# The root of a pass's layer normalization on ScalarE instead of GpSimd, and its last steps two substeps later

## The diff under test

In pass 3 ScalarE takes sqrt(var + eps) (`ln_std`, at substep 12 of a slot), and VectorE takes the reciprocal and multiplies it with d^-1/2. GpSimd's two operations and VectorE's Newton step (four operations) remain in pass 2 only. The scale and bias step moves from substep 11 of the slot to 13, the ReLU from 15 to 17, and the subtraction from 16 to 18. As a slot is 14 substeps, 17 and 18 are substeps 3 and 4 of the next group's slot; ScalarE copies that group's product at 3 (ahead of the ReLU, in the order of the code) and scales at 5.

```diff
--- before.py
+++ after.py
@@ -270,9 +270,10 @@
         PASS_SILU = places({1: 8, 2: 7})
         PASS_SCALE = places({3: 5})
         PASS_STATS = places({2: 8, 3: 8})
-        PASS_AFFINE = places({2: 11, 3: 11})
-        PASS_HI = places({1: 8, 2: 15, 3: 15})
-        PASS_LO = places({1: 9, 2: 16, 3: 16})
+        PASS_STD = places({3: 12})
+        PASS_AFFINE = places({2: 11, 3: 13})
+        PASS_HI = places({1: 8, 2: 15, 3: 17})
+        PASS_LO = places({1: 9, 2: 16, 3: 18})
 
 
 
@@ -385,15 +386,14 @@
                     pool.wait_ge(h_ready, i - 1)
                 first_norm(i)
 
-            for sweep in (2, 3):
-                for q in range(NQ):
-                    n = LN_BEFORE[sweep] + q
-                    pool.wait_ge(mv_ready, n + 1)
-                    pool.tensor_tensor(std[:, :], mv[:, :, 1], eps_sb[:, :].to_broadcast([P, GB]), ALU.add)\
-                        .then_inc(std_ready, 1)
-                    pool.wait_ge(std_ready, n + 1)
-                    pool.tensor_tensor(rstd[:, :], std[:, :], minus_half[:, :].to_broadcast([P, GB]), ALU.pow)\
-                        .then_inc(rstd_ready, 1)
+            for q in range(NQ):
+                n = LN_BEFORE[2] + q
+                pool.wait_ge(mv_ready, n + 1)
+                pool.tensor_tensor(std[:, :], mv[:, :, 1], eps_sb[:, :].to_broadcast([P, GB]), ALU.add)\
+                    .then_inc(std_ready, 1)
+                pool.wait_ge(std_ready, n + 1)
+                pool.tensor_tensor(rstd[:, :], std[:, :], minus_half[:, :].to_broadcast([P, GB]), ALU.pow)\
+                    .then_inc(rstd_ready, 1)
 
         @block.scalar
         def _(act):
@@ -416,8 +416,8 @@
                 act.wait_ge(mv0_ready, chain_n(i) + 1)
                 act.activation(std0[:, blocks], mv0[:, blocks, 1], ACT.Sqrt, bias=eps_sb[:, 0:1]).then_inc(std0_ready, 1)
 
-            def ln_std(q):
-                n = LN_BEFORE[0] + q
+            def ln_std(sweep, q):
+                n = LN_BEFORE[sweep] + q
                 act.wait_ge(mv_ready, n + 1)
                 act.activation(std[:, :], mv[:, :, 1], ACT.Sqrt, bias=eps_sb[:, 0:1]).then_inc(std_ready, 1)
 
@@ -492,7 +492,7 @@
                 if n in DRAIN and runs[DRAIN[n][0]][2] == 0:
                     copy_partial(*DRAIN[n])
                 if n in STD:
-                    ln_std(STD[n])
+                    ln_std(0, STD[n])
                 if n in RELU:
                     ln_relu(0, RELU[n])
                 if n == DSQ[1]:
@@ -519,6 +519,8 @@
                     silu(*PASS_SILU[n])
                 if n in PASS_SCALE:
                     scale_z(*PASS_SCALE[n])
+                if n in PASS_STD:
+                    ln_std(*PASS_STD[n])
                 if n in PASS_HI:
                     sweep, q = PASS_HI[n]
                     if sweep == 1:
@@ -615,11 +617,15 @@
 
             def ln_affine(sweep, q):
                 n = LN_BEFORE[sweep] + q
-                if sweep == 0:
+                if sweep != 2:
                     dve.wait_ge(std_ready, n + 1)
                     dve.reciprocal(rstd[:, :], std[:, :]).then_inc(rstd_ready, 1)
                     dve.wait_ge(rstd_ready, n + 1)
-                    dve.tensor_copy(lnscale[:, :], rstd[:, :]).then_inc(lnscale_ready, 1)
+                    if sweep == 0:
+                        dve.tensor_copy(lnscale[:, :], rstd[:, :]).then_inc(lnscale_ready, 1)
+                    else:
+                        dve.tensor_tensor(lnscale[:, :], rstd[:, :], d_isqrt[:, GB * q:GB * q + GB], ALU.mult)\
+                           .then_inc(lnscale_ready, 1)
                 else:
 
                     m = 3 * (n - LN_BEFORE[2])
```

## The computation

```python
x = x + L0(relu(layernorm(x)));  x = x + L1(relu(layernorm(x)))
x = x + L2(relu(layernorm(x)));  x = x + L3(relu(layernorm(x)))

layernorm(x) = (x - mean) / sqrt(var + 1e-5)              # over 128 features
L0(h) = (adj / rowsum) @ h @ W_in + (adj.T / colsum) @ h @ W_out
L1(h): x1 = swish(adj @ h @ W + b);  return swish(adj @ x1 @ W + b)
L2(h) = relu(norm(adj + I) @ h @ W + b)                   # norm: d^-1/2 on both sides
L3(h) = relu(norm(adj + I) @ (h @ W) + b)                 # d = rowsum(adj + I)
```

## The kernel as it stood

| what | value |
|---|---|
| time, median of 3 runs | 1113.02 us (1112.81 to 1114.36) |
| the profiled execution, its own time | 1112.82 us |
| its span in the profile | 1111.0 us |
| granted TensorE clock, mean | 0.999 of full speed |
| PE busy | 1094.4 us (99%) |
| DVE busy | 1045.5 us (94%) |
| ACT busy | 918.9 us (83%) |
| POOL busy | 57.4 us (5%) |
| HBM traffic | 367 GB/s over the span |
| chain that ended last | PE 83%, DVE 14%, ACT 1%, POOL 1% |

### One profiled run, no edit

One profiled execution on the slowest core, in us unless ns is written; L12 is line 12 of the kernel. 1 busy time (PEld: TensorE's weight loads), 2 busy tenths in 40 slices (PEclk: granted clock), 3 DMA queues, 4 the chain that ended last, 5 costly groups with the idle time before them and its releaser, 6 DMA issues.

```text
span 1111.0 us, 14659 instructions
## 1 busy us (share of the span) xinstructions
PE 1094.4 (99%) x4992; PEld 908.3 (82%) x4992; DVE 1045.5 (94%) x1443; ACT 918.9 (83%) x1304; POOL 57.4 (5%) x46
## 2 busy tenths in 40 slices
PE   6999999999999999999999999999999999999998
PEld 5888888888888888888888888888887877878886
DVE  7899998999999999989989899999989999999997
ACT  7899998798788688888787788888888988887774
POOL 2000000000000000000000021121111121110000
PEclk9999999999999999999999999999999999999999
DMA  9999999999998999999999999999999999999992
GB/s 344 409 409 407 403 399 359 355 397 409 364 373 310 357 409 409 409 390 356 353 377 399 373 348 361 368 353 372 359 383 329 389 349 344 378 371 401 354 366 107
DMA packets 113834, 408.35 MB, mean 368 GB/s; under 512 B 12640, under 2 KB 13920, under 8 KB 113760
## 3 DMA queue, kind: packets, MB, share of 16 engines
q1 hardware_dynamic: 113760, 407.42, 96.7%
HBM read 405.27 MB, written 2.10 MB: 367 GB/s over the span
## 4 chain that ended last, share of the span: by engine, by line
PE 83%; DVE 14%; ACT 1%; issue 1%; POOL 1%; DMA 1%; SPq 0%; ACTq 0%
PE bank L800 53%; PE bank L804 27%; DVE a_lo L551 11%; PE bank L821 3%; DVE stats L609 1%; DMA raw<-in_adj_t_dram 1%; DVE x_sb L699 0%; DVE zt L690 0%; DVE h_lo L602 0%; POOL std L392 0%; PE bank L811 0%; DVE raw L545 0%; ACT a_hi L412 0%; DVE mv L613 0%; POOL act_raw L378 0%
## 5 line engine op out<-in xcount | busy, mean ns | idle before, releaser
L551 DVE TENSOR_TENSOR a_lo<-raw,a_hi 128x1024 fp32r<-128x1024 f32 x560 | 657.4, 1218 | 31.9 <-ACT a_hi L410 14.0
L800 PE MATMUL bank<-a_hi,h_hi 128*128 128x512 f32 x1400 | 436.5, 393 | 9.0 <-ACT a_hi L412 9.0
L410 ACT ACTIVATE a_hi<-raw 128x1024 fp32r<-128x1024 f32 x368 | 379.4, 1056 | 73.3 <-PE bank L804 64.9
L804 PE MATMUL bank<-a_lo,h_hi 128*128 128x512 f32 x1400 | 433.3, 391 | 3.3 <-DVE a_lo L551 3.2
L800 PE MATMUL bank<-a_hi,h_lo 128*128 128x512 f32 x1400 | 432.2, 390 | 0.0
L804 PEld LDWEIGHTS bank<-a_lo,h_hi 128*128 128x128 f32 x1400 | 262.2, 188 | 62.4 <-DVE a_lo L551 8.1
L800 PEld LDWEIGHTS bank<-a_hi,h_hi 128*128 128x128 f32 x1400 | 260.0, 188 | 60.6 <-issue 9.0
L800 PEld LDWEIGHTS bank<-a_hi,h_lo 128*128 128x128 f32 x1400 | 263.4, 188 | 55.4
L412 ACT ACTIVATE a_hi<-raw 128x1024 fp32r<-128x1024 f32 x192 | 201.8, 1054 | 23.3 <-PE bank L804 10.4
L551 DVE TENSOR_TENSOR a_lo<-acc,a_hi 128x1024 fp32r<-128x1024 f32 x144 | 170.7, 1217 | 6.0 <-ACT a_hi L410 4.4
L410 ACT ACTIVATE a_hi<-acc 128x1024 fp32r<-128x1024 f32 x144 | 147.6, 1059 | 24.6 <-PE bank L804 23.4
(11 more groups left out here) (77 smaller groups left out, 410.8 us busy)
## 6 DMA issues: line engine op xcount, KB each, us to landing
raw<-in_adj_t_dram SPq DMA_DIRECT2D x496, 512.0 KB, 6.7
acc<-in_adj_t_dram SPq DMA_DIRECT2D x144, 512.0 KB, 6.2
raw<-in_adj_dram SPq DMA_DIRECT2D x128, 512.0 KB, 7.9
out_dram<-x_sb SPq DMA_DIRECT2D x7, 256.0 KB, 5.1
x_sb<-in_x_dram SPq DMA_DIRECT2D x3, 512.0 KB, 9.1
x_sb<-in_x_dram SPq DMA_DIRECT2D x2, 256.0 KB, 3.1
out_dram<-x_sb SPq DMA_DIRECT2D x2, 128.0 KB, 1.7
w_sb<-in_L_gnn_W_dram SPq DMA_DIRECT2D x3, 64.0 KB, 9.0
```

What stands on the lines that cost most here:

```text
L410: act.activation(sub_hi_of(n), sub_raw(n), ACT.Copy).then_inc(sub_hi, 1)
L551: dve.tensor_tensor(sub_lo_of(n), sub_raw(n), sub_hi_of(n).bitcast(F32), ALU.subtract).then_inc(sub_lo, 1)
L800: pe.matmul(bank[half][:, :], weights, hi_a[:, half * GW:(half + 1) * GW], start=start and weights is hi_w, stop=False)
L804: last = pe.matmul(bank[half][:, :], hi_w, lo_a[:, half * GW:(half + 1) * GW], start=False, stop=stop)
```

## Forecast, written ahead of the run

The prediction took VectorE to bound pass 3. Savings of 1.4 us in small operations and 1.2 us of waiting for GpSimd, with the moved steps at zero, gave 1113.0 - 2.6 = 1110.4 us, range 1107.8 to 1113.4 us.

## Measured

New time over old: 0.9973, so close to no change.

The changed kernel took 1109.84 us (median of 12 runs, 1109.53 to 1111.13), the kernel before 1112.78 us (12 runs). The ratio is 0.9973, with a 95% interval of 0.9966 to 0.9981: 2.1 to 3.8 us faster.

A forecast was written before the change was run, and what follows sets the result against it.

The forecast's parts named there:

- the forecast's sum of 2.6 us: Pass 3: 1.4 us of smaller VectorE operations and 1.2 us of waiting for GpSimd, taken off 1113.0 us.
- VectorE is the limit, so what it is spared comes off the end: Pass 3, eight groups: VectorE, busy 29.79 of 30 us, sets the pace, so its savings shorten the kernel nearly whole.
- A reciprocal and a product instead of the four-operation Newton step save 0.17 us a group, 1.4 us in eight: VectorE before the bias factor in pass 3: 0.51 us becomes 0.34 us in each group.
- The wait for GpSimd's power, 1.2 us once in the pass, goes: VectorE in pass 3 no longer waits for GpSimd's power: 1.2 us saved, once.
- Moving the last steps by two substeps is worth nothing by itself: Pass 3, affine step, ReLU and subtraction two substeps later: effect taken as zero, slight lean to filling a 0.46 us stall.
- a stall that the shift might lengthen or fill: Pass 3, 0.46 us on the chain before the next bias step; effect taken as zero, slight lean to filling.
- The root fits into ScalarE's slack: Pass 3: a 128x4 root on ScalarE, at most 0.48 us, within its over 4 us to spare in 30.
- The way to slower: Pass 3: ReLU and scaling delay ScalarE's splits, VectorE loses 6.4 us in all, 1116.8 us; slower by over 0.2%: chance 0.11.

## Afterwards

### Why the prediction was right

The forecast was 1110.4 us, between 1107.8 and 1113.4 us; 1109.84 us were measured.

The main cause: with the root on ScalarE, VectorE, which paces pass 3 (29.79 of 30 us busy before and after), is spared the wait for GpSimd and part of its small operations, and nothing else became the limit. Its stretch from the first to the last of pass 3's eight bias steps (one in each group) fell from 145.0 to 142.5 us, by 2.5 us, of the 2.9 us by which the medians differ (1112.78 to 1109.84 us). Of these 2.5 us the wait is 1.3 us, and the smaller operations 1.2 us: six of the seven intervals became 0.12 to 0.18 us shorter, and the one with the wait 1.45 us. So the forecast's sum of 2.6 us fits what the traces show of the change, 2.5 us. The other 0.4 us lie inside the interval of 2.1 to 3.8 us and weren't traced to anything; the two profiled executions differ by 0.65 us at the first bias step of that pass (821.94 and 821.29 us), ahead of anything that was changed.

- *VectorE is the limit, so what it is spared comes off the end.* Right. VectorE has no idle time of over 0.1 us between these bias steps after the change, and before it only the 1.18 us of the wait. TensorE, which takes over the chain in the eighth group, did so 3.13 us earlier after the change; less the 0.65 us with which the two profiled executions already began the pass, that is the whole 2.48 us. TensorE was busy 29.88 of 30 us after the change, so it is likely to be the next limit; its ends are modelled, and no run tested that.
- *A reciprocal and a product instead of the four-operation Newton step save 0.17 us a group, 1.4 us in eight.* Nearly right: 0.51 us became 0.32 us, and a group without a wait became 0.18 us shorter. But only seven groups count, some 1.2 us, since in the eighth the chain is TensorE's by then.
- *The wait for GpSimd's power, 1.2 us once in the pass, goes.* Right in size: the group that had it became 1.45 us shorter, 0.18 us of it the smaller operations, so the wait cost 1.27 us. Behind it lay more than the prediction saw. It looked like one slow operation, but it is in all three traces in which VectorE needs GpSimd's result in pass 3 (two of the kernel before, one with its last steps moved), always once and with 1.18 us idle, in the second or the fifth group. GpSimd's tiny add, 1.09 us as a rule, was held for 3.96 us until VectorE's unbroken run of subtractions had ended. With the steps moved by two substeps, and so five subtractions to run instead of three, the held add took 6.64 us, and it ended each time within 0.1 us of the last subtraction. An ordinary add ends so after the first: one began at 826.90 us and ended at 827.99 us, 0.06 us after the subtraction beside it. The Trainium skill's page "SBUF — State Buffer" (section "SBUF: two separate sides") says that a VectorE operation with two SBUF inputs and a GpSimd operation that reads SBUF take a shared port pair as an exclusive lock for the whole instruction, and the other fully blocks. The traces agree that the add waits for a subtraction's end; the page's lock covers one instruction, and here an add was held over three and over five subtractions in a row. That this lock is the cause is argued from the page and these ends; no run here tested it. The held add comes only in the two groups with small adds to the diagonal between the first subtractions, in one of the two in each trace; why not in both, the traces don't tell.
- *Moving the last steps by two substeps is worth nothing by itself.* Right. With the places alone moved the kernel took 1111.99 us (ratio 0.9992, 0.9983 to 1.0001) and kept its 144.9 us between the bias steps; with the root on ScalarE and the old places it took 1109.94 us and 142.7 us. A later use didn't outrun the add, since the add was held until the user's own run of subtractions ended. The 0.46 us before the bias step at 864.16 us, which the prediction called a stall that the shift might lengthen or fill, is none: three of VectorE's subtractions ran there from 859.62 to 863.11 us and the next began at 863.02 us.
- *The root fits into ScalarE's slack.* Right: the root takes 0.30 us, and ScalarE went from 25.37 to 26.01 us busy in 30. Its wait moved from the ReLU to the root. The prediction didn't name the load of the activation table ahead of the first root, 1.28 us; it cost VectorE nothing, as the first group too became shorter.
- *The way to slower, ReLU and scaling so close that VectorE runs dry 0.8 us more a group,* did not occur: every one of the seven intervals became shorter. Nor did the root at the old places starve VectorE, although a sum of whole durations gave up to 1.9 us a group; ScalarE's splits last 1.05 us each but start 0.95 us after one another.
- That GpSimd's work by itself slows VectorE was ruled out: with its add and power put back beside the changed kernel, for nobody, the time was 1110.37 us (ratio to before 0.9981, 0.9972 to 0.9990) and the stretch from the first to the last bias step 142.4 us, as without them.

### What to carry to other kernels

Where VectorE runs two-input operations back to back, don't put GpSimd into a chain that VectorE waits for: a tiny operation there can be held until that run ends (6.64 us here for an add of 1.09 us), and placing its use two substeps later left the wait as it was. Give the step to an engine that has slack, and count the gain only over the groups in which the spared engine is on the chain. A single wait in one trace can be a regular cost whose place varies: a second trace tells.

### What the runs showed of the hardware

- GpSimd's power of 128x4 took 1.01 us when VectorE stood still, 1.02 us when it began beside VectorE's small operations, and 1.86 to 2.07 us when it began during a subtraction; its add was held for up to 6.64 us. VectorE's subtractions were as long beside them as elsewhere (1.22 us).
- The table load ran while ScalarE would have waited: with the root at the old places it began at 824.81 us and the root only at 827.10 us, with the statistics. The Trainium skill's page "ScalarE: Activation LUTs" (What ACT_TABLE_LOAD costs) gives 1283 ns and a drain of 1380 ns besides. The trace has the 1283 ns; in the changed kernel the load's start at 825.98 us and the root's at 827.27 us leave no room for a drain between them, nor is there one before the load, which began 0.02 us after the split ahead of it.
